# Softmax denominators by logarithm and exponential, and work in chunks, in two combining stages

**Profile.** The page is one execution under the profiler, slowest core; times in us unless marked ns, Lnnn a source line. Parts: engine busy times, 40 slices in busy tenths (PEclk is TensorE's granted clock), DMA queues, the critical chain, the costliest instruction groups (busy, mean ns, idle before and its releaser), DMA issues. The chain is left out here.

```text
span 3753.5 us, 73312 instructions
## 1 busy us (share of the span) xinstructions
PE 3066.9 (82%) x23925; PEld 1648.9 (44%) x23925; DVE 2241.2 (60%) x3755; ACT 2086.3 (56%) x3805; POOL 1286.9 (34%) x1223
## 2 busy tenths in 40 slices
PE   2788886249638888836999999999999999999997
PEld 1332332113312232314665565566556556655653
DVE  6888887652347777764555555545555555555553
ACT  1477676012105666624666666666666666666664
POOL 0000000014225556514543453344335334534540
PEclk6588779579858999978999999999999999999998
DMA  5221121124231211123111111111111111111111
GB/s 198 82 84 53 60 72 67 48 52 112 55 43 28 38 35 34 34 64 104 42 45 42 41 52 30 47 39 48 30 48 53 30 42 44 49 31 52 38 35 41
DMA packets 195374, 200.80 MB, mean 53 GB/s; under 512 B 119109, under 2 KB 125909, under 8 KB 190250
## 3 DMA queue, kind: packets, MB, share of 16 engines
q1 hardware_dynamic: 193938, 195.86, 19.1%
q10 hardware_dynamic: 1080, 0.25, 0.0%
HBM read 100.23 MB, written 29.46 MB: 35 GB/s over the span
## 5 line engine op out<-in xcount | busy, mean ns | idle before, releaser
L2427 POOL TENSOR_TENSOR tr_t<-tr_t 128x512 f32<-128x512 f32 x384 | 488.8, 1273 | 707.4 <-DVE tr_t L2271 707.0
L2434 POOL TENSOR_TENSOR tr_nq<-tr_t,tr_rn 128x512 f32<-128x512 f32 x384 | 392.5, 1044 | 393.4 <-ACT tr_rn L2167 393.4
L1638 DVE TENSOR_REDUCE attn_mp<-attn_ps 128x1 f32<-128x512 f32 (+3 forms) x660 | 394.1, 656 | 143.1 <-PE attn_ps L1494 64.1
L2132 ACT ACTIVATE tr_pr<-tr_ps 128x768 f32<-128x768 f32 x264 | 213.9, 810 | 375.6 <-PE tr_ps L1954 375.2
L2270 DVE TENSOR_TENSOR tr_t<-tr_ps,tr_tab 128x512 f32<-128x512 f32 x384 | 263.3, 686 | 245.8 <-ACT tr_sq L2141 245.8
L2280 DVE TENSOR_TENSOR tr_o<-tr_ps,tr_rd 128x384 f32<-128x384 f32 (+1 forms) x264 | 144.0, 545 | 426.8 <-ACT tr_rd L2157 419.0
L1969 PE MATMUL tr_ps<-tr_w,tr_xs 128*128 128x512 f32 x768 | 372.6, 607 | 29.5 <-DVE tr_xs L2298 26.4
L684 DVE TENSOR_REDUCE attn_mcol<-attn_ps 128x1 f32<-128x512 f32 x548 | 357.4, 682 | 49.4 <-PE attn_ps L529 39.4
L1600 ACT ACTIVATE attn_pr<-attn_ps 128x768 f32<-128x768 f32 (+2 forms) x352 | 295.3, 870 | 150.7 <-PE attn_ps L1521 149.8
L668 ACT ACTIVATE attn_pr<-attn_ps 128x512 f32<-128x512 f32 x512 | 272.7, 600 | 88.1 <-DVE attn_ps L706 68.9
L1954 PE MATMUL tr_ps<-tr_qT,tr_kT 64*128 64x96 f32 (+1 forms) x4224 | 301.8, 283 | 0.0
(11 more groups left out here) (260 smaller groups left out, 5082.7 us busy)
## 6 DMA issues: line engine op xcount, KB each, us to landing
tr_v<-tr_va SPq DMA_DIRECT2D x144, 192.0 KB, 2.6
attn_ka<-scratch_kp SPq DMA_DIRECT2D x72, 294.0 KB
tr_v<-tr_va SPq DMA_DIRECT2D x144, 128.0 KB, 2.4
moe_cb<-scratch_combineT SPq DMA_DIRECT2D x32, 512.0 KB
tr_w<-in_w_half SPq DMA_DIRECT2D x12, 1024.0 KB
tr_v<-tr_va SPq DMA_DIRECT2D x48, 256.0 KB, 2.4
scratch_kp<-proj_parts SPq DMA_DIRECT2D x36, 256.0 KB
attn_km<-scratch_kp SPq DMA_DIRECT2D x72, 98.0 KB
```

Source lines behind the costliest of these rows:

```text
L1638: dve.tensor_reduce(dst, src, AX.X, ALU.max).then_inc(maxed, 1)
L2427: pool.tensor_tensor(t12[:, slot, i, 0, :], t12[:, slot, i, 0, :], t12[:, slot, i, 1, :], ALU.add).then_inc(summed, 1)
L2434: pool.tensor_tensor(nq[:, slot, i, :].rearrange("p (h e) -> p h e", e=DH), t12[:, slot, i, 0, :].rearrange("p (h e) -> p h e", e=DH), rn[ ...
```

**Timings so far.**

| | before |
|---|---|
| median of 3 runs | 3750.16 us (3745.32 to 3753.55) |
| the profiled execution, its time | 3755.21 us |
| the profiled execution, its span | 3753.5 us |
| mean granted TensorE clock | 0.904 |
| first combining stage, first DMA issue to end of last eviction | 656.92 to 723.61 us |
| second combining stage, the same | 1626.14 to 1686.13 us |
| busy share: TensorE, VectorE, ScalarE, GpSimd | 82%, 60%, 56%, 34% |

**Task.**

```python
# layer 0
local_ctx = jnp.einsum('bhqk,bhkd->bhqd', jax.nn.softmax(scores, axis=-1), v)
sigma_q = jax.nn.elu(q) + 1.0
num = jnp.einsum('bhqk,hkv->bhqv', sigma_q, M)
den = jnp.einsum('bhqk,hk->bhq', sigma_q, z) + 1e-06
global_attn = num / den[..., None]
gate = jax.nn.sigmoid(gate_alpha)
combined = gate * local_ctx + (1.0 - gate) * global_attn
out = combined.transpose(0, 2, 1, 3).reshape(b, s, D_MODEL) @ Wo.T + bo
...
# layer 1
lam = jnp.exp(jnp.sum(lambda_q1 * lambda_k1)) - jnp.exp(jnp.sum(lambda_q2 * lambda_k2)) + LAMBDA_INIT
aw = aw[:, :, 0] - lam * aw[:, :, 1]            # softmax weights of the two halves
attn = jnp.einsum('bhqk,bhkd->bhqd', aw, v) * (1.0 - LAMBDA_INIT)
y = jnp.transpose(attn, (0, 2, 1, 3)).reshape(Bx, Sx, Hx) @ Wproj
y = jnp.transpose(y, (0, 2, 1)).reshape(Bx, Sx, Hx) @ Wproj
```

**Change tried.** In both stages ScalarE takes the logarithm of the denominators and then the exponential of its negative, where VectorE took a reciprocal. The set of activation functions that holds both is preloaded. The sigmoid of the gate becomes an exponential, an addition and a reciprocal, and the factor 1 - gate goes into the block of weights `mblk` of the first stage. Loads are reordered, and what followed the denominators goes by batch or by chunk of 512 tokens.

```diff
 # stage_combine0
 sp:
             sp.dma_start(qT[:], d["x_stash"][1]).then_inc(q_back, 16)
+            for dst, src in ((mrep, d["mrep"]), (z, d["z"]), (blk, d["headblk"])):
+                sp.dma_start(dst[:], src).then_inc(weights, 16)
+            sp.dma_start(gate[:, 0:1], d["alpha"].partition_broadcast(P)).then_inc(weights, 16)
             for b in range(B):
...
+                # den, then num, counted in sums[b]
-            for dst, src in ((wo, d["woT"]), (bo, d["bo"]), (mrep, d["mrep"]), (z, d["z"]), (blk, d["headblk"])):
+            for dst, src in ((wo, d["woT"]), (bo, d["bo"])):
                 sp.dma_start(dst[:], src).then_inc(weights, 16)
 act:
-            act.wait_ge(weights, 16 * 6)
-            act.activation(gate[:, 1:2], gate[:, 0:1], ACT.Sigmoid).then_inc(gate_ready, 1)
+            act.preload_act_table_set("natural_log_exp_and_others")
             act.wait_ge(neg_ready, 1)
             act.activation(neg[:], neg[:], ACT.Exp).then_inc(exp_ready, 1)
+            act.wait_ge(weights, 16 * 6)
+            act.activation(gate[:, 3:4], gate[:, 0:1], ACT.Exp, scale=-1.0).then_inc(gate_ready, 1)
+            for b in range(B):
+                cols = slice(b * S, (b + 1) * S)
+                act.wait_ge(sums[b], 32)
+                act.activation(den[:, cols], den[:, cols], ACT.Ln).then_inc(den_log, 1)
+                act.wait_ge(den_log, b + 1)
+                act.activation(den[:, cols], den[:, cols], ACT.Exp, scale=-1.0).then_inc(den_ready, 1)
 pe:
...
+                pe.matmul(ps[:, 4 + c, :], zblk[:], sig[:, c * CH:(c + 1) * CH], start=True, stop=True)
+                pe.matmul(ps[:, c, :], mblk[:], sig[:, c * CH:(c + 1) * CH], start=True, stop=True).then_inc(glob, 1)
             for c in range(NC):
+                pe.wait_ge(mixed, c + 1)
                 pe.matmul(ps[:, c, :], wo[:], num[:, c * CH:(c + 1) * CH],
                           start=True, stop=True).then_inc(projected, 1)
 dve:
             dve.wait_ge(weights, 16 * 6)
-            link(dve.tensor_tensor(mblk[:], mrep[:], blk[:], ALU.mult))
             link(dve.tensor_scalar(zblk[:], blk[:], z[:, 0:1], None, ALU.mult))
             dve.wait_ge(exp_ready, 1)
-            dve.tensor_tensor(sig[:], sig[:], neg[:], ALU.add).then_inc(blocks_ready, 1)
+            link(dve.tensor_tensor(sig[:], sig[:], neg[:], ALU.add))
             dve.wait_ge(gate_ready, 1)
+            link(dve.tensor_scalar(gate[:, 3:4], gate[:, 3:4], 1.0, None, ALU.add))
+            link(dve.reciprocal(gate[:, 1:2], gate[:, 3:4]))
             link(dve.tensor_scalar(gate[:, 2:3], gate[:, 1:2], -1.0, 1.0, ALU.mult, ALU.add))
-            dve.wait_ge(sums, 16 * 4)
-            link(dve.reciprocal(den[:], den[:]))
-            link(dve.tensor_tensor(num[:], num[:], den[:], ALU.mult))
-            dve.wait_ge(glob, 1)
+            dve.scalar_tensor_tensor(mblk[:], mrep[:], gate[:, 2:3], blk[:], ALU.mult,
+                                     ALU.mult).then_inc(blocks_ready, 1)
             for c in range(NC):
...
+                dve.wait_ge(glob, c + 1)
                 link(dve.tensor_scalar(g, ps[:, 4 + c, :], 1e-6, None, ALU.add))
                 link(dve.reciprocal(g, g))
                 link(dve.tensor_tensor(g, g, ps[:, c, :], ALU.mult))
-            link(dve.tensor_scalar(glob_den[:], glob_den[:], gate[:, 2:3], None, ALU.mult))
-            dve.scalar_tensor_tensor(num[:], num[:], gate[:, 1:2], glob_den[:], ALU.mult,
-                                     ALU.add).then_inc(mixed, 1)
+                dve.wait_ge(den_ready, c // 2 + 1)
+                link(dve.tensor_tensor(num[:, cols], num[:, cols], den[:, cols], ALU.mult))
+                dve.scalar_tensor_tensor(num[:, cols], num[:, cols], gate[:, 1:2], g, ALU.mult,
+                                         ALU.add).then_inc(mixed, 1)

 # stage_combine1
 sp:
+            # for each batch: den and num of both halves; lam and wp behind those of batch 0
 act:
+            act.preload_act_table_set("natural_log_exp_and_others")
+            for b in range(B):
+                cols = slice(b * S, (b + 1) * S)
+                act.wait_ge(sums[b], 64)
+                for j in range(2):
+                    act.activation(den[j][:, cols], den[j][:, cols], ACT.Ln).then_inc(den_log, 1)
+                for j in range(2):
+                    act.wait_ge(den_log, 2 * b + j + 1)
+                    act.activation(den[j][:, cols], den[j][:, cols], ACT.Exp, scale=-1.0).then_inc(den_ready, 1)
+                if b == 0:
+                    act.wait_ge(lam_sum, 1)
+                    act.activation(lsum[:, 0:2], lsum[:, 0:2], ACT.Exp).then_inc(lam_exp, 1)
 pe:
-            pe.wait_ge(mixed, 4)
             for b in range(B):
+                pe.wait_ge(mixed, 2 * b + 2)
 dve:
-            for j in range(2):
-                dve.wait_ge(sums[j], 16 * 4)
-                link(dve.reciprocal(den[j][:], den[j][:]))
-                link(dve.tensor_tensor(num[j][:], num[j][:], den[j][:], ALU.mult))
-            link(dve.scalar_tensor_tensor(num[0][:], num[1][:], lsum[:, 3:4], num[0][:], ALU.mult, ALU.add))
             for b in range(B):
+                cols = slice(b * S, (b + 1) * S)
+                for j in range(2):
+                    dve.wait_ge(den_ready, 2 * b + j + 1)
+                    link(dve.tensor_tensor(num[j][:, cols], num[j][:, cols], den[j][:, cols], ALU.mult))
...
+                link(dve.scalar_tensor_tensor(num[0][:, cols], num[1][:, cols], lsum[:, 3:4], num[0][:, cols],
+                                              ALU.mult, ALU.add))
```

More of the change, by code:

```diff
@@ L741, in stage_combine0 @@
         mblk, zblk = st.sb("mblk", [P, P]), st.sb("zblk", [P, P])
-        gate = st.sb("gate", [P, 3])
+        gate = st.sb("gate", [P, 4])
         sig, neg = st.sb("sig", [P, T]), st.sb("neg", [P, T])
         ps = st.ps("ps", [P, 8, CH])
-        weights, sums, chain = st.sem("weights"), st.sem("sums"), st.sem("chain")
+        weights, chain = st.sem("weights"), st.sem("chain")
+        sums = [st.sem("sums0"), st.sem("sums1")]
+        den_log, den_ready = st.sem("den_log"), st.sem("den_ready")
         q_back, x_back = st.sem("q_back"), st.sem("x_back")
@@ L754, in _ @@
             sp.dma_start(qT[:], d["x_stash"][1]).then_inc(q_back, 16)
+            for dst, src in ((mrep, d["mrep"]), (z, d["z"]), (blk, d["headblk"])):
+                sp.dma_start(dst[:], src).then_inc(weights, 16)
+            sp.dma_start(gate[:, 0:1], d["alpha"].partition_broadcast(P)).then_inc(weights, 16)
             for b in range(B):
                 rows = d["o0"][b * H0:(b + 1) * H0, :, :]
-                sp.dma_start(num[:, b * S:(b + 1) * S], rows[:, 0:HD, :]).then_inc(sums, 16)
                 sp.dma_start(den[:, b * S:(b + 1) * S],
-                             rows[:, HD:HD + 1, :].broadcast_to((H0, HD, S))).then_inc(sums, 16)
-            for dst, src in ((wo, d["woT"]), (bo, d["bo"]), (mrep, d["mrep"]), (z, d["z"]), (blk, d["headblk"])):
+                             rows[:, HD:HD + 1, :].broadcast_to((H0, HD, S))).then_inc(sums[b], 16)
+                sp.dma_start(num[:, b * S:(b + 1) * S], rows[:, 0:HD, :]).then_inc(sums[b], 16)
+            for dst, src in ((wo, d["woT"]), (bo, d["bo"])):
                 sp.dma_start(dst[:], src).then_inc(weights, 16)
-            sp.dma_start(gate[:, 0:1], d["alpha"].partition_broadcast(P)).then_inc(weights, 16)
             sp.dma_start(xT[:], d["x_stash"][0]).then_inc(x_back, 16)
@@ L794, in _ @@
             dve.wait_ge(weights, 16 * 6)
-            link(dve.tensor_tensor(mblk[:], mrep[:], blk[:], ALU.mult))
             link(dve.tensor_scalar(zblk[:], blk[:], z[:, 0:1], None, ALU.mult))
             dve.wait_ge(exp_ready, 1)
-            dve.tensor_tensor(sig[:], sig[:], neg[:], ALU.add).then_inc(blocks_ready, 1)
+            link(dve.tensor_tensor(sig[:], sig[:], neg[:], ALU.add))
             dve.wait_ge(gate_ready, 1)
+            link(dve.tensor_scalar(gate[:, 3:4], gate[:, 3:4], 1.0, None, ALU.add))
+            link(dve.reciprocal(gate[:, 1:2], gate[:, 3:4]))
             link(dve.tensor_scalar(gate[:, 2:3], gate[:, 1:2], -1.0, 1.0, ALU.mult, ALU.add))
-            dve.wait_ge(sums, 16 * 4)
-            link(dve.reciprocal(den[:], den[:]))
-            link(dve.tensor_tensor(num[:], num[:], den[:], ALU.mult))
-            dve.wait_ge(glob, 1)
+            dve.scalar_tensor_tensor(mblk[:], mrep[:], gate[:, 2:3], blk[:], ALU.mult,
+                                     ALU.mult).then_inc(blocks_ready, 1)
             for c in range(NC):
-                g = glob_den[:, c * CH:(c + 1) * CH]
+                cols = slice(c * CH, (c + 1) * CH)
+                g = glob_den[:, cols]
+                dve.wait_ge(glob, c + 1)
                 link(dve.tensor_scalar(g, ps[:, 4 + c, :], 1e-6, None, ALU.add))
@@ L1685, in _ @@
         def _(sp):
-            sp.dma_start(wp[:], d["wproj"]).then_inc(weights, 16)
-            for j in range(4):
```

(38 more changed lines are left out.)

**Effect.** Faster: a run takes 1.1% less time than it did.

The kernel took 3710.63 us after the change (median of 4 runs, 3703.78 to 3716.20), against 3750.66 us before (median of 4, 3745.32 to 3753.55). The ratio is 0.9894, with a 95% interval of 0.9873 to 0.9915: faster by about 40 us.

What follows compares the result with a forecast made beforehand. The prediction took VectorE's chain to bound both combining stages, which stand alone between barriers, with loading bounding the second after the change. Gains of 17.5 and 21.5 us sum to 39 us, so 3711 us, range 3702 to 3722.

Steps and rivals of the forecast that it cites:

- beside the block matmuls: First stage: ScalarE's logarithm and exponential, about 1 us per batch and pass, were to hide behind the matmuls.
- starting the chunks after the first pair of matmuls: First stage: four chunks of work were to start at 679, after two cold matmuls, and take 24.4 us.
- The wait for six weight loads: First stage start: weights still wait for all six loads, two behind the sums, so their landing stays at 672.2.
- Blocks: First stage, after the weights land: 3.5 us for blocks and sigma, with no table load in between.
- The first two block matmuls: First stage, after the blocks: 3.4 us for the first two matmuls, cold, ending at 679.
- each chunk: First stage, four chunks: each 3.35 us of reciprocal and about 2.75 us of other steps, to 703.5.
- the last projection with its eviction: First stage end: only the last projection remains, some 2 us in place of 6.51, plus 0.69 us eviction, to 706.
- the landing of the first batch: Second stage: first batch's loads, now first, land near 1638, the second's near 1648, so loading bounds it.
- ScalarE's passes, the product, the mix and the scaling: Second stage, after loading: four ScalarE passes, about 4 us, then one product, mix and scaling, 4 us, to 1656.
- the matmuls, projections and evictions behind them: Second stage end: eight small matmuls, the projections and evictions take 8.5 us, to 1664.5.
- The other side: Stages behind get a lower TensorE clock: 2,050 us growing 2.5%, 51 us, would give 3762 us; slower given 0.02.

**Why the prediction was right.**

The prediction was 3711 us, and 3710.63 us was measured. It held that the two combining stages lie alone between barriers, that VectorE's chain sets their length, and that taking the 12.95 us reciprocals off it and overlapping the projections would give 17.5 us in the first stage and 21.5 us in the second, 39 us in all. The stages gave 16.1 and 22.3 us, 38.4 us in all. That the total came within half a microsecond of the forecast is luck: the misses of the two stages partly cancel, and the four runs behind the median spread over 12 us.

**The main cause.** The gain comes from moving the inversion of the denominators from VectorE to ScalarE. With that alone put back, and the chunks, load orders and gate left as changed, the kernel took 3746.1 us, 0.13% less than before (interval 0.04 to 0.23%), and the two stages took 118.9 us, where they had taken 126.7 us before and 88.3 us after the change: 30.6 of the 38.4 us were lost. VectorE needs 12.95 us for a reciprocal of 2048 columns; ScalarE needs 1.04 us for the logarithm and 1.06 us for the exponential of 1024. In the first stage these passes run beside VectorE's preparation of the blocks, and not beside the block matmuls as forecast: they ended 0.6 us after the first matmul had started. In the second stage those on the first batch run under the loads of the second. Only those on the second batch lie on the chain: 2.98 us from the landing of its last load to VectorE's next step.

The Trainium skill, page "ScalarE: Activation LUTs", section "What ACT_TABLE_LOAD costs", gives 186 ns and 0.833 ns for each column for an activation whose scale and bias are immediates; worked out from that page, an estimate for 1024 columns is 1.04 us, and the trace agrees (1.04 and 1.06 us). The page "VectorE: DVE Perf Modes" of the Trainium skill, section "First, the fixed hardware budget", says that a reciprocal is an iterated divide. The traces show 3.35 us for 512 columns and 12.95 us for 2048, so 6.25 ns for each further column (9.60 us over 1536), where a product of two tiles took 2.29 us for 2048.

**The parts are not additive.** The inversion alone, in the kernel before, gained 21.6 us in the stages (3732.6 us in all); all the rest without it gained 7.8 us, 6.9 us of them in the first stage, where by the trace 4.4 us come from projecting by chunk (one projection of 2.1 us left at the end in place of 6.51 us for all four) and 2.2 us from blocks that no longer wait for the sigmoid and the table load behind it; neither was put back alone. Together they gained 38.4 us, so 9.0 us appear only together. In the first stage the reason is shown: the long reciprocal had covered the block matmuls, and without it VectorE stood idle for 5.68 us until the last of these eight. With a wait for each chunk of 512 tokens added, the idle time was 0.20 us and the stage went from 61.3 to 55.1 us. The prediction had this right without saying so, by starting the chunks after the first pair of matmuls. In the second stage, work by batch with its order of loads is worth 0.9 us while VectorE is the bound, and 6.1 us (43.75 to 37.65 us) once it is not; in the timeline after the change ScalarE and VectorE work off the first batch while the second is still loading.

**First stage, step by step.** The wait for six weight loads was taken as unchanged: 15.3 us into the stage before and after. Blocks were ready 3.6 us later (3.5 forecast). The first two block matmuls took 3.9 us (3.4 forecast), each chunk 6.22 us (6.1 forecast) and the last projection with its eviction 2.8 us (2.7 forecast), so only that last projection lay behind the mix, as forecast. The stage ended at 50.6 us, where the forecast was 49.1 us; the gain was 16.1 us, not 17.5 us. The mis-sized terms are the first two matmuls, which ran at a granted clock of 0.52, and the chunks, by half a microsecond each.

**Second stage.** The prediction put the landing of the first batch at 12 us into the stage and of the second at 22 us and concluded that loading would bound it; 12.5 and 21.65 us were measured, and ScalarE waited 5.12 us for that last load. The prediction gave no working for the two landings. From the last landing, ScalarE's passes, the product, the mix and the scaling took 7.9 us (8 forecast), and the matmuls, projections and evictions behind them 8.1 us (8.5 forecast). The gain was 22.3 us against 21.5 us. That the first batch's loads come first matters little: with the loads in the old order the stage took 39.3 us against 37.65 us, and in two pairs of executions the same code differed by 1.0 and 1.1 us.

**The other side.** The fear was that the stages behind would run at a lower TensorE clock. The granted clock of the stretch behind the second stage was 0.98 before and after, and its length 2067.4 and 2064.8 us.

**What to carry to other kernels.**

Where one engine's chain fills a stage, look for its slowest operation per column and ask which idle engine can do it another way; two fast passes elsewhere can beat one slow one, here 2.1 us for 1024 columns against 6.55 us. Then look at what the removed step had covered, since a wait for a whole batch of earlier work appears in its place unless it is split too. A load moved forward helps only if the wait counts that load and not those left behind: with four loads awaited in place of six, the first stage fell from 50.6 to 43.2 us.

**What was not expected of the hardware.**

Projecting by chunk spreads the four projections of the first stage over some 21 us, and TensorE fell back to the lower of its two clock levels between them. Stretches of the first stage after the change (length, busy time of TensorE matmul, weight load, VectorE, ScalarE and GpSimd, granted clock, DMA share, GB/s): the block matmuls from the second pair on, the projection of the first chunk right behind them, and the projections of the three chunks that follow.

```profile
674.20:679.30 5.10, 5.10 (x12) 1.90 (x10) 5.00 (x4) 0.00 (x0) 0.00 (x0) 1.00 0.00 0
680.50:681.70 1.20, 1.13 (x2) 0.30 (x2) 1.17 (x2) 0.01 (x1) 0.00 (x0) 1.00 0.00 0
686.70:688.90 2.20, 2.08 (x2) 0.50 (x2) 2.17 (x2) 0.04 (x1) 0.00 (x0) 0.50 0.00 0
692.90:695.10 2.20, 2.07 (x2) 0.50 (x2) 2.17 (x3) 0.02 (x1) 0.00 (x0) 0.50 0.00 0
699.10:701.30 2.20, 2.07 (x2) 0.50 (x2) 0.04 (x1) 0.00 (x0) 0.00 (x0) 0.50 0.00 0
```

The first projection ran at a granted clock of 1.00, which is 2.4 GHz, 1.2 us after the last block matmul, and took 1.13 us. The other three followed 5.09, 4.15 and 4.15 us of idle TensorE and ran at 0.50, which is 1.2 GHz, in 2.07 to 2.08 us. Only the last lies on the chain that ends the stage, so by these rows an estimate of what the lower clock costs there is 0.9 us.

The kernel before was no better off. It projected all four chunks in a row behind 29.74 us of idle TensorE, and the granted clock was 0.50 from 716.4 to 721.7, through three of them. The start of the row and its last 2.4 us, in the same columns:

```profile
716.30:717.90 1.60, 1.52 (x2) 0.84 (x3) 0.02 (x1) 0.00 (x0) 0.00 (x0) 0.50 0.00 0
720.50:722.90 2.40, 2.38 (x4) 0.67 (x2) 0.00 (x0) 1.07 (x2) 0.00 (x0) 0.67 0.00 0
```

In both kernels, then, three of the four projections ran at the lower level; what the chunks changed is that only one of the three is still on the chain.
